# The scaled first half of the probability sum: made by ScalarE in place of GpSimd

## The chip, the cores and the metric

The kernel runs on one core of a Trainium2 chip. A core has TensorE (matrix products, in the profile PE; its weight loads are PEld), VectorE (DVE), ScalarE (ACT), GpSimd (POOL) and SyncE (SP, which issues most transfers). Each engine works through its own list of instructions in order, and waits between engines are waits on semaphores. The metric is device microseconds for one launch.

## The reference, cut to what matters

```
h = layernorm(x) * (1 + ca) + sa                      # x: 8 batches x 256 tokens x 256
q, k, v = split(h @ w_qkv)                            # 16 heads of 128
probs  = softmax(q @ k.T / sqrt(128))                 # per head, 256 x 256
out    = (probs @ v), heads joined, @ w_o
x      = x + ga * out
h = layernorm(x) * (1 + cb) + sb
x = x + gb * (mixture of 8 experts, the best 2 of each token, + a shared expert)(h)
```

The subscripts of the reference's einsum for the values are `bhqk,bhkd->bhkd`: the sum runs over the queries q and not over the keys k. So what is wanted of the probabilities is only their sum over the queries for each key, and the values are v times that sum. All is float32.

## The kernel before, in words

**Attention.** One unit is one head of one batch, 8 x 16 = 128 units. The program of each engine is a loop over steps (batch b, head h); one step handles stages of several units, since each stage lags behind by a fixed number of steps (table `LAG`): the products for queries and keys are those of unit h, the scores those of h-1, the exponentials of h-2, the probability sum of h-3, the values' product of h-4, the query sums and the product of both of h-5, the split of the values of h-6, the output projection of h-7. The order inside a step is the order in which the functions are called in each engine's `step`. Each operand of a product is split into a high part (`_hi`, rounded by ScalarE) and a low part (`_lo`, the rest), and a product is three matmuls (function `three`, line 502).

**The probability sum.** The queries are two halves of 128 (the partitions); `probs` holds exp(score - max) for both halves, `rsum` the sum of each row, `rinv` its inverse (VectorE, line 1125). `half_sum` multiplies the first half by its `rinv` in place. `full_sum` (VectorE, line 1137) multiplies the second half by its `rinv` and adds the first: `psum`. ScalarE then makes `psum_hi` (`split_psum`), GpSimd `psum_lo` (line 1520), and TensorE sums both over the partitions with a matrix of ones (lines 631, 632). In the first batch `half_sum` is VectorE's, from step (1, 0) on it is GpSimd's: 128 - 13 = 115 units.

**The other work in these lists.** GpSimd also makes `o_lo` (line 1526), the low part of the values; the modulation of the second layer norm (`modulate2`, lines 1535 and 1537); from step (5, 9) on the scatter of token rows to the experts' lists (line 1570, a transfer with indices that GpSimd issues: 15 steps with one scatter each, and four with two late in batch 7 and behind it); and in batch 7 four weight splits (`eg_lo`, line 1561). VectorE carries the layer norms, cut into small operations between its stages (`then_part`), and in batches 5 and 7 the choice of experts (`choose`, `rows_for`, `list_blocks`). ScalarE's step is: query sums `qsum`, `o_hi`, two exponentials (line 818), `qk_hi` (line 811), `psum_hi`; VectorE's is `rinv`, the product `vals`, `psum`, the row maxima `smax`, `qk_lo` (line 1115), with the small operations between.

Waits that matter below: TensorE's scores of a unit wait for its `qk_lo`; the products with ones wait for `psum_lo`, a step later; VectorE's `psum` waits for `half_sum`'s semaphore `half_done`, and for the `psum_lo` of two units before, since `psum` has two buffers.

**Behind the attention** lie 55 items of the mixture (16 tiles of the shared expert, 39 blocks of rows for the experts), then rows are gathered and added up. Their order on each engine is fixed too.

Of the kernel before, what the change touches and what calls it, by code (L numbers as in the profile page):

```python
# [5 lines left out]
P = 128  # L6
ALU = mybir.AluOpType
ACT = mybir.ActivationFunctionType
# [17 lines left out]
def adaln_block(nc, x, w_qkv, w_o, w_gu, w_down, sh_gu, sh_down, gate_t, cond, wmod, ident_in, upper_in,  # L26
                consts_in, modd, xs, ys, out):
    B, S, D = x.shape
# [34 lines left out]
    with ctx:  # L63
        BASE = 16512

        def at(name, shape, off, dt=F32):
            n = 4
            for s in shape[1:]:
                n *= s
            assert off % 32 == 0 and BASE + off + n <= 229368, name  # L70
            return nc.alloc_sbuf_tensor_at(name, shape, dt, offset=BASE + off)

        def sem(name):
            return ctx.enter_context(nc.semaphore(name))
# [47 lines left out]
        probs = at("probs", [P, 2, TT, S], EA + 20480)  # L122
# [25 lines left out]
        rinv = at("rinv", [P, 2, TT], EA + 45792)  # L148
# [101 lines left out]
        rinv_done = sem("rinv_done")  # L250
        half_done = sem("half_done")
# [73 lines left out]
        LAG = dict(scores=1, smax=1, exp=2, qsum_p=3, v=4, qsum=5, vals=5, split=6, wo=7)  # L325
# [39 lines left out]
        def turn(b, h, lag, stage):  # L365
            bb, g = (b, h - lag) if h >= lag else (b - 1, h - lag + NH)
            if not isinstance(b, int) or (0 <= bb < B):
                stage(bb, g, bb * NH + g)

        def wait(eng, s, value):  # L370
            if not isinstance(value, int) or value > 0:
                eng.wait_ge(s, value)

        def some(b, first):
            return not isinstance(b, int) or b >= first
# [418 lines left out]
        def _(act):  # L794
# [4 lines left out]
            def copy(dst, src):  # L799
                return nc.scalar.activation(dst, src, ACT.Copy)  # L800

            def split_head(h):
                act.wait_ge(w_in[h % SLOTS], 64 * (h // SLOTS + 1))
                raw = wraw[:, h % SLOTS, :]
                copy(wq_hi[:, h].rearrange("p a c d -> p (a c d)"), raw[:, 0:3 * D])
                copy(wo_hi[:, h, :], raw[:, 3 * D:4 * D]).then_inc(w_hi_done, 1)
# [6 lines left out]
            def exponentials(b, g, u):  # L813
# [6 lines left out]
                                             accum_out=rsum[:, r, t:t + 1])  # L820
                e.then_inc(exp_done, 1)

            def split_psum(b, g, u):
                wait(act, v_made, u - 1)
                act.wait_ge(psum_done, u + 1)
                copy(psum_hi[:, g % 2, :], psum[:, g % 2, :]).then_inc(psum_hi_done, 1)
# [11 lines left out]
            def modulation_rows(part):  # L838
                act.wait_ge(mod_tr, part + 1)
                if part:  # L840
                    copy(rowbuf[0:B, 0, :], bank[7][0:B, 0:D]).then_inc(mod_out, 1)
                else:
                    copy(tokens[0:B].rearrange("p k d -> p (k d)"), bank[7][0:B, 0:2 * D]).then_inc(mod_out, 1)

            def tokens_out(b):
                act.wait_ge(h2_done, b + 1)
                act.wait_ge(w_lo_done, NH)
                act.wait_ge(wo_lo_done, NH)
                copy(hrow[:, bass.ds(TT * b, TT), :], tokens[:]).then_inc(hrow_done, 1)
                act.wait_ge(h2_tr, b + 1)  # L850
                act.wait_ge(hrow_done, b + 1)
                copy(h2T[:], tr).then_inc(h2T_done, 1)
# [5 lines left out]

            def step(b, h):
                turn(b, h, LAG["qsum"], query_sums)  # L860
                turn(b, h, LAG["split"], split_values)
                turn(b, h, LAG["exp"], exponentials)
                turn(b, h, 0, split_qk)
                turn(b, h, LAG["qsum_p"], split_psum)
                if isinstance(b, int) and b == 0 and h + 3 < NH:
                    split_head(h + 3)
                if isinstance(b, int) and b == 0 and h - MOD_ROWS_STEP in (0, 1):
                    modulation_rows(h - MOD_ROWS_STEP)
                if some(b, 2) and not (isinstance(b, int) and b == B):
                    if h == TOKENS_STEP:  # L870
                        tokens_out(b - 2)
                    if h == LOGITS_STEP:
                        logits_out(b - 2)
# [4 lines left out]
            for b in range(2):  # L878
                for h in range(NH):
                    step(b, h)  # L880
# [622 lines left out]
        def _(pool):  # L1503
# [4 lines left out]
                                        f32(wq_hi[:, h].rearrange("p a c d -> p (a c d)")),  # L1508
                                        ALU.subtract).then_inc(w_lo_done, 1)

            def half_sum(b, g, u):
                r = g % 2
                pool.wait_ge(rinv_done, u + 1)
                nc.gpsimd.tensor_tensor(probs[:, r, 0, :], probs[:, r, 0, :],  # L1514
                                        rinv[:, r, 0:1].to_broadcast([P, S]), ALU.mult).then_inc(half_done, 1)

            def split_psum(b, g, u):
                r = g % 2
                pool.wait_ge(psum_hi_done, u + 1)
# [17 lines left out]
                nc.gpsimd.tensor_tensor(tokens[:], tokens[:], wide(0), ALU.add).then_inc(h2_done, 1)  # L1537

            def step(b, h):
                if some(b, 1):  # L1540
                    turn(b, h, LAG["qsum_p"], half_sum)
                turn(b, h, LAG["split"], split_values)
                turn(b, h, LAG["qsum_p"], split_psum)
                if h == 0 and some(b, 2):
                    modulate2(b - 2)
# [115 lines left out]
```

## Time and profile before

| what | value |
|---|---|
| median of three runs | 756.05 us (756.05 to 757.84) |
| the profiled execution's own time | 757.59 us |
| its span, first to last instruction | 755.8 us |
| TensorE's mean granted clock | 0.969 of full speed |
| busy: TensorE, VectorE, ScalarE, GpSimd | 685.7, 566.4, 435.2, 382.3 us |

The profile is of one execution. Times in it are microseconds from the span's start. A row of the timeline is a start, a duration, the engine, the line and the operation, the tile written and those read; in brackets stands how long the engine had idled before it, and what ended that. A granted clock of 1.00 is TensorE's upper level, 2.4 GHz; 0.50 is the lower, 1.2 GHz.

### The profile page before, as it was taken

How to read it: one execution, taken by the hardware profiler on the slowest of the kernel's cores; microseconds unless marked ns; L12 is line 12 of the kernel's file. 1: busy time of each engine (PE TensorE's matmuls, PEld its weight loads, DVE VectorE, ACT ScalarE, POOL GpSimd, SP SyncE). 2: the span in 40 equal slices, each digit the busy share in tenths (PEclk: the TensorE clock that was granted, in tenths of full speed). 3: DMA queues.
4: the chain of work that ended last, by engine and by line, in shares of the span. 5: the costliest groups of instructions: out<-in, count | busy, mean ns of one | idle time of the engine just before them, and what ended most of it. 6: DMA issues, size and time to landing. Idle time of an engine off the chain costs nothing.

```text
span 755.8 us, 17180 instructions
## 1 busy us (share of the span) xinstructions
PE 685.7 (91%) x5374; PEld 671.7 (89%) x5374; DVE 566.4 (75%) x1443; ACT 435.2 (58%) x1329; POOL 382.3 (51%) x474
## 2 busy tenths in 40 slices
PE   4988999999999999999999999998747998999980
PEld 4988999999999999999998999997747988999980
DVE  4899878868868877886886689688945566654488
ACT  3777666666666666666554666665544653555430
POOL 3567555555565565556377765646772004000673
PEclk9999999999999999999999999999976999999995
DMA  7647500070051016000011000014223223332243
GB/s 240 181 113 238 164 1 4 13 237 1 15 176 60 14 46 190 0 15 16 1 43 37 34 30 1 16 60 124 59 90 117 74 92 112 97 121 72 85 136 122
DMA packets 74879, 61.39 MB, mean 81 GB/s; under 512 B 4576, under 2 KB 69232, under 8 KB 74808
## 3 DMA queue, kind: packets, MB, share of 16 engines
q1 hardware_dynamic: 71736, 52.11, 22.6%
q0 software_dynamic: 3072, 8.39, 3.4%
q8 instruction: 37, 0.61, 0.3%
q14 instruction: 34, 0.28, 0.1%
HBM read 32.28 MB, written 28.21 MB: 80 GB/s over the span
## 4 chain that ended last, share of the span: by engine, by line
PE 68%; DVE 15%; POOL 7%; issue 6%; ACT 2%; DMA 1%; SPq 0%; POOLq 0%; DVEq 0%; ACTq 0%
PE bank L502 46%; PE bank L684 5%; PE bank L686 4%; PE bank L685 4%; POOL xs L1570 3%; DVE psum L1137 2%; DVE smax L1121 2%; PE bank L741 2%; DVE qk_lo L1115 2%; POOL probs L1514 1%; PE bank L631 1%; PE bank L632 1%; PE bank L703 1%; DVE probs L1130 1%; POOL o_lo L1526 1%
## 5 line engine op out<-in xcount | busy, mean ns | idle before, releaser
L502 PE MATMUL bank<-h_hi,wq_hi 128*128 128x256 f32 (+1 forms) x768 | 221.7, 289 | 4.3 <-DVE h_lo L987 4.3
L502 PE MATMUL bank<-h_hi,wq_lo 128*128 128x256 f32 (+1 forms) x768 | 219.1, 285 | 0.0
L502 PE MATMUL bank<-h_lo,wq_hi 128*128 128x256 f32 (+1 forms) x768 | 218.9, 285 | 0.0
L1520 POOL TENSOR_TENSOR psum_lo<-psum,psum_hi 128x256 fp32r<-128x256 f32 x128 | 96.3, 752 | 134.2 <-ACT psum_hi L800 134.2
L502 PEld LDWEIGHTS bank<-h_hi,wq_hi 128*128 128x128 f32 x768 | 149.2, 194 | 4.8 <-POOL wq_lo L1507 4.7
L502 PEld LDWEIGHTS bank<-h_hi,wq_lo 128*128 128x128 f32 x768 | 149.3, 194 | 0.0
L502 PEld LDWEIGHTS bank<-h_lo,wq_hi 128*128 128x128 f32 x768 | 149.2, 194 | 0.0
L1137 DVE SCALAR_TENSOR_TENSOR psum<-probs,rinv 128x256 f32<-128x256 f32 x128 | 95.8, 748 | 40.2 <-POOL probs L1514 38.5
L818 ACT ACTIVATE probs<-bank,smax 128x256 f32<-128x256 f32 x256 | 118.1, 470 | 0.0
L800 ACT ACTIVATE psum_hi<-psum 128x256 fp32r<-128x256 f32 x128 | 53.8, 421 | 97.6 <-DVE psum L1137 95.4
L1526 POOL TENSOR_TENSOR o_lo<-vals,o_hi 128x256 fp32r<-128x256 f32 x128 | 96.1, 750 | 23.2 <-ACT o_hi L800 23.0
L800 ACT ACTIVATE qsum<-bank 128x256 f32<-128x256 f32 x128 | 48.6, 379 | 95.2 <-PE bank L632 95.0
L1121 DVE TENSOR_REDUCE smax<-bank 128x2 f32<-128x512 f32 x128 | 87.6, 684 | 17.1 <-PE bank L502 16.0
L1514 POOL TENSOR_TENSOR probs<-probs,rinv 128x256 f32<-128x256 f32 x115 | 71.0, 617 | 53.5 <-DVE rinv L1125 52.2
L502 PE MATMUL bank<-qk_hi 128*128 128x256 f32 x256 | 75.2, 294 | 19.5 <-DVE qk_lo L1115 19.4
L1144 DVE TENSOR_TENSOR vals<-bank,qsum 128x256 f32<-128x256 f32 x128 | 53.6, 419 | 51.3 <-ACT qsum L800 50.6
L1115 DVE SCALAR_TENSOR_TENSOR qk_lo<-bank,qk_hi 128x512 fp32r<-128x512 f32 x128 | 86.8, 678 | 2.9 <-ACT qk_hi L811 2.8
L502 PE MATMUL bank<-o_hi,wo_hi 128*128 128x256 f32 x256 | 75.3, 294 | 8.4 <-POOL o_lo L1526 6.6
L811 ACT ACTIVATE qk_hi<-bank 128x512 fp32r<-128x512 f32 x128 | 77.0, 602 | 9.3 <-PE bank L502 9.2
L502 PE MATMUL bank<-o_lo,wo_hi 128*128 128x256 f32 x256 | 74.3, 290 | 0.0
L502 PE MATMUL bank<-o_hi,wo_lo 128*128 128x256 f32 x256 | 74.2, 290 | 0.0
L1580 POOL DMA_INDIRECT y<-ys,out_row x32 | 33.4, 1044 | 78.1 <-DMA ys<-y_ring 68.7
(205 smaller groups left out, 1762.9 us busy)
## 6 DMA issues: line engine op xcount, KB each, us to landing
xs<-zeros SPq DMA_DIRECT2D x8, 2048.0 KB, 12.7
wraw<-in_w_qkv SPq DMA_DIRECT2D x48, 128.0 KB, 2.5
xg<-xs SPq DMA_DIRECT2D x39, 128.0 KB, 2.0
ys<-y_ring SPq DMA_DIRECT2D x39, 128.0 KB, 1.7
eg_raw<-in_w_gu SPq DMA_DIRECT2D x8, 352.0 KB, 3.1
x_ln<-in_x SPq DMA_DIRECT2D x8, 256.0 KB, 2.8
wraw<-in_w_o SPq DMA_DIRECT2D x16, 128.0 KB, 2.5
x<-in_x SPq DMA_DIRECT2D x8, 256.0 KB, 4.0
```

The lines of the kernel that those rows point to most:

```text
L502: mm = nc.tensor.matmul(dst, lhs[k][i], rhs[k][j], start=start and k == 0 and m == 0, stop=stop and k == n - 1 and m == 2, skip_group_chec ...
L684: nc.tensor.matmul(dst, l_hi, r_hi, start=k == 0, stop=False)
L800: return nc.scalar.activation(dst, src, ACT.Copy)
L811: nc.scalar.activation(qk_hi[:, g % 2], qk_ps[g % 2], ACT.Copy, scale=ROOT).then_inc(qk_hi_done, 1)
L818: e = nc.scalar.activation(probs[:, r, t, :], s_ps[r][:, t, :], ACT.Exp, bias=smax[:, r, t:t + 1], scale=1.0, accum_out=rsum[:, r, t:t + 1])
L1115: nc.vector.scalar_tensor_tensor(qk_lo[:, g % 2], qk_ps[g % 2], ROOT, f32(qk_hi[:, g % 2]), ALU.mult, ALU.subtract).then_inc(qk_lo_done, 1)
L1121: nc.vector.tensor_reduce(smax[:, r, :], s_ps[r], AX_X, ALU.max, negate=True).then_inc(smax_done, 1)
L1137: nc.vector.scalar_tensor_tensor(psum[:, r, :], probs[:, r, 1, :], rinv[:, r, 1:2], probs[:, r, 0, :], ALU.mult, ALU.add).then_inc(psum_do ...
L1144: nc.vector.tensor_tensor(vals[:, r, :], v_ps[r][:, 0, :], qsum[:, r, :], ALU.mult).then_inc(vals_done, 1)
L1514: nc.gpsimd.tensor_tensor(probs[:, r, 0, :], probs[:, r, 0, :], rinv[:, r, 0:1].to_broadcast([P, S]), ALU.mult).then_inc(half_done, 1)
L1520: nc.gpsimd.tensor_tensor(psum_lo[:, r, :], psum[:, r, :], f32(psum_hi[:, r, :]), ALU.subtract).then_inc(psum_lo_done, 1)
L1526: nc.gpsimd.tensor_tensor(o_lo[:, r, :], vals[:, r, :], f32(o_hi[:, r, :]), ALU.subtract).then_inc(o_lo_done, 1)
```

## The change

From step (1, 0) on, `half_sum` is an activation on ScalarE (Copy with a per-partition factor `rinv`), called second in its step, behind `query_sums` and ahead of `split_values`. GpSimd's function and call are gone. The first batch's 13 units on VectorE stay.

```diff
@@ block.scalar
+            def half_sum(b, g, u):
+                r = g % 2
+                act.wait_ge(rinv_done, u + 1)
+                nc.scalar.activation(probs[:, r, 0, :], probs[:, r, 0, :], ACT.Copy,
+                                     scale=rinv[:, r, 0:1]).then_inc(half_done, 1)
...
             def step(b, h):
                 turn(b, h, LAG["qsum"], query_sums)
+                if some(b, 1):
+                    turn(b, h, LAG["qsum_p"], half_sum)
                 turn(b, h, LAG["split"], split_values)
                 turn(b, h, LAG["exp"], exponentials)
@@ block.gpsimd
-            def half_sum(b, g, u):
-                r = g % 2
-                pool.wait_ge(rinv_done, u + 1)
-                nc.gpsimd.tensor_tensor(probs[:, r, 0, :], probs[:, r, 0, :],
-                                        rinv[:, r, 0:1].to_broadcast([P, S]), ALU.mult).then_inc(half_done, 1)
...
             def step(b, h):
-                if some(b, 1):
-                    turn(b, h, LAG["qsum_p"], half_sum)
                 turn(b, h, LAG["split"], split_values)
```

GpSimd's list where batch 6 begins, among the steps with one scatter, before (line 1514 is `half_sum`, 1535 and 1537 are the modulation, 1570 a scatter):

```order
L1520 TENSOR_TENSOR psum_lo<-psum,psum_hi 128x256
L1535 TENSOR_TENSOR yT<-yT,rowbuf 128x512
L1537 TENSOR_TENSOR yT<-yT,rowbuf 128x512
L1570 DMA xs<-hrow,row_i 16384x256
L1514 TENSOR_TENSOR probs<-probs,rinv 128x256
L1526 TENSOR_TENSOR o_lo<-vals,o_hi 128x256
L1520 TENSOR_TENSOR psum_lo<-psum,psum_hi 128x256
```

and now (in the changed file these lines stand 2 lower):

```order
L1522 TENSOR_TENSOR psum_lo<-psum,psum_hi 128x256
L1537 TENSOR_TENSOR yT<-yT,rowbuf 128x512
L1539 TENSOR_TENSOR yT<-yT,rowbuf 128x512
L1570 DMA xs<-hrow,row_i 16384x256
L1528 TENSOR_TENSOR o_lo<-vals,o_hi 128x256
L1522 TENSOR_TENSOR psum_lo<-psum,psum_hi 128x256
```

The scaling is gone from between a scatter and `o_lo`; of each step there a scatter and two subtractions are left, and once the modulation.

ScalarE's list in a step of any batch from the second on, before:

```order
L800 ACTIVATE qsum<-bank 128x256
L800 ACTIVATE o_hi<-vals 128x256
L818 ACTIVATE probs,rsum<-bank,smax 128x256 x2
L811 ACTIVATE qk_hi<-bank 128x512
L800 ACTIVATE psum_hi<-psum 128x256
```

and now:

```order
L800 ACTIVATE qsum<-bank 128x256
L826 ACTIVATE probs<-probs,rinv 128x256
L800 ACTIVATE o_hi<-vals 128x256
L818 ACTIVATE probs,rsum<-bank,smax 128x256 x2
L811 ACTIVATE qk_hi<-bank 128x512
L800 ACTIVATE psum_hi<-psum 128x256
```

The scaling, line 826, stands ahead of `o_hi`, both exponentials and `qk_hi`, and with it its wait for VectorE's `rinv`; before, nothing ahead of `psum_hi` on ScalarE waited for VectorE's work of the same step.

GpSimd's list at the end of the attention, before:

```order
L1514 TENSOR_TENSOR probs<-probs,rinv 128x256
L1526 TENSOR_TENSOR o_lo<-vals,o_hi 128x256
L1520 TENSOR_TENSOR psum_lo<-psum,psum_hi 128x256
L1535 TENSOR_TENSOR yT<-yT,rowbuf 128x512
L1537 TENSOR_TENSOR yT<-yT,rowbuf 128x512
L1570 DMA xs<-hrow,row_i 16384x256 x2
L1514 TENSOR_TENSOR probs<-probs,rinv 128x256
L1526 TENSOR_TENSOR o_lo<-vals,o_hi 128x256
L1520 TENSOR_TENSOR psum_lo<-psum,psum_hi 128x256
L1514 TENSOR_TENSOR probs<-probs,rinv 128x256
L1526 TENSOR_TENSOR o_lo<-vals,o_hi 128x256
L1520 TENSOR_TENSOR psum_lo<-psum,psum_hi 128x256
```

and now:

```order
L1528 TENSOR_TENSOR o_lo<-vals,o_hi 128x256
L1522 TENSOR_TENSOR psum_lo<-psum,psum_hi 128x256
L1537 TENSOR_TENSOR yT<-yT,rowbuf 128x512
L1539 TENSOR_TENSOR yT<-yT,rowbuf 128x512
L1570 DMA xs<-hrow,row_i 16384x256 x2
L1528 TENSOR_TENSOR o_lo<-vals,o_hi 128x256
L1522 TENSOR_TENSOR psum_lo<-psum,psum_hi 128x256
L1528 TENSOR_TENSOR o_lo<-vals,o_hi 128x256
L1522 TENSOR_TENSOR psum_lo<-psum,psum_hi 128x256
```

Here three scalings are gone: one behind each pair of scatters (the first pair stands just ahead of these rows), and one between the last two units.

## Rows read from the trace of the kernel before

**Rows 1.** Windows view, four stretches: busy us and count per engine, granted clock, DMA.

```profile
300.98:364.61 63.63, 63.63 (x535) 63.63 (x534) 51.16 (x135) 40.85 (x132) 34.94 (x50) 1.00 0.03 9
364.60:425.90 61.30, 56.91 (x448) 55.19 (x447) 47.52 (x134) 32.57 (x107) 40.65 (x53) 0.97 0.09 31
514.20:549.20 35.00, 26.23 (x199) 25.22 (x197) 31.68 (x74) 19.77 (x57) 25.88 (x28) 0.95 0.31 92
549.20:576.40 27.20, 17.39 (x88) 15.79 (x89) 12.53 (x22) 12.89 (x35) 17.87 (x19) 0.67 0.25 77
```

**Rows 2.** Timeline of TensorE, line 632 alone: start, duration, instruction.

```profile
245.03 0.28 PE L632 MATMUL bank<-psum_lo,ones 128*128 128x256 f32 x1
...
289.46 0.28 PE L632 MATMUL bank<-psum_lo,ones 128*128 128x256 f32 x1
...
374.81 0.28 PE L632 MATMUL bank<-psum_lo,ones 128*128 128x256 f32 x1
...
425.90 0.28 PE L632 MATMUL bank<-psum_lo,ones 128*128 128x256 f32 x1
```

**Rows 3.** The page's costliest groups: busy us, mean ns, idle before, releaser.

```profile
L1137 DVE SCALAR_TENSOR_TENSOR psum<-probs,rinv 128x256 f32<-128x256 f32 x128 | 95.8, 748 | 40.2 <-POOL probs L1514 38.5
```

**Rows 4.** Timeline of one scatter step, GpSimd and VectorE; brackets: idle before, releaser.

```profile
389.40 1.01 POOL L1570 DMA_INDIRECT xs<-hrow,row_i  x1 [0.15 <-issue]
...
390.44 0.62 POOL L1514 TENSOR_TENSOR probs<-probs,rinv 128x256 f32<-128x256 f32 x1
...
391.18 0.86 DVE L1137 SCALAR_TENSOR_TENSOR psum<-probs,rinv 128x256 f32<-128x256 f32 x1 [1.68 <-POOL probs L1514]
...
393.53 1.01 POOL L1570 DMA_INDIRECT xs<-hrow,row_i  x1 [0.15 <-issue]
```

**Rows 5.** Timeline of VectorE in a step where it is late.

```profile
504.02 0.15 DVE L1125 RECIPROCAL rinv<-rsum 128x2 f32<-128x2 f32 x1
...
506.37 0.67 DVE L1115 SCALAR_TENSOR_TENSOR qk_lo<-bank,qk_hi 128x512 fp32r<-128x512 f32 x1
```

**Rows 6.** Timeline of ScalarE in one step, and one group of its operations by shape.

```profile
497.87 0.41 ACT L800 ACTIVATE o_hi<-vals 128x256 fp32r<-128x256 f32 x1
...
499.08 0.60 ACT L811 ACTIVATE qk_hi<-bank 128x512 fp32r<-128x512 f32 x1
...
L949 ACT ACTIVATE hrow<-bank,sgate 128x256 f32<-128x256 f32 x16 | 7.6, 476 | 10.7 <-PE bank L686 10.7
```

**Rows 7.** Line view of 1137 (duration min/median/max); timeline of VectorE, TensorE in a plain step.

```profile
L1137 DVE SCALAR_TENSOR_TENSOR psum<-probs,rinv x128: 470/861/961, 28.2 to 566.4; 128x256 f32<-128x256 f32 x128
...
304.07 0.68 DVE L1115 SCALAR_TENSOR_TENSOR qk_lo<-bank,qk_hi 128x512 fp32r<-128x512 f32 x1
...
306.38 0.28 PE L502 MATMUL bank<-qk_hi 128*128 128x256 f32 x1
```

**Rows 8.** Timeline of VectorE: the low halves of queries and keys, six steps apart.

```profile
311.88 0.68 DVE L1115 SCALAR_TENSOR_TENSOR qk_lo<-bank,qk_hi 128x512 fp32r<-128x512 f32 x1
...
336.30 0.68 DVE L1115 SCALAR_TENSOR_TENSOR qk_lo<-bank,qk_hi 128x512 fp32r<-128x512 f32 x1
```

**Rows 9.** GpSimd from 549.9 to 563.2 us: first scatter, then groups by line.

```profile
549.98 1.48 POOL L1570 DMA_INDIRECT xs<-hrow,row_i  x1
...
L1570 POOL DMA_INDIRECT xs<-hrow,row_i x4 | 4.4, 1109 | 0.9 <-issue 0.8
...
L1526 POOL TENSOR_TENSOR o_lo<-vals,o_hi 128x256 fp32r<-128x256 f32 x2 | 1.5, 743 | 0.0
...
L1535 POOL TENSOR_TENSOR yT<-yT,rowbuf 128x512 f32<-128x512 f32 x1 | 1.3, 1261 | 0.0
```

**Rows 10.** Timeline of TensorE at the end of attention.

```profile
562.71 0.58 PE L502 MATMUL bank<-o_hi,wo_hi 128*128 128x256 f32 x1 [2.65 <-POOL o_lo L1526]
...
567.13 0.58 PE L502 MATMUL bank<-o_hi,wo_hi 128*128 128x256 f32 x1 [1.06 <-POOL o_lo L1526]
...
570.08 0.41 PE L632 MATMUL bank<-psum_lo,ones 128*128 128x256 f32 x1
```


## The prediction

> **What bounds the kernel now.** I read the windows view first, one line for each stage, since the shares of the whole span average over stages with different limits. Then I read the timeline of line 632, TensorE's last matmul of a step, for the pace; then the page's costliest groups and the chain of waits, to see who stops whom; and last the timelines of single steps. The reader is to see three kinds of stage.
>
> In a plain batch (300.98 to 364.61) TensorE is busy 63.63 of 63.63 us, ScalarE 40.85, GpSimd 34.94 [rows 1]: TensorE sets the pace and the rest is hidden. A plain step has slack besides: `qk_lo` ends at 304.07 + 0.68 = 304.75, and TensorE reads it at 306.38, 1.63 us later [rows 7].
>
> From 374.81 to 425.90 the eleven steps from the end of a batch's step 8 to the end of the next one's step 3 take 51.09 us, where those of an earlier batch take 289.46 - 245.03 = 44.43: 6.66 us are lost [rows 2]. GpSimd holds them. A scatter at 389.40 takes 1.01; behind it stands `half_sum` at 390.44; VectorE, idle for 1.68, gets `psum` going at 391.18; then come `psum_hi` and `psum_lo`, and GpSimd's next scatter starts at 393.53: a loop of 1.04 + 0.74 + 2.35 = 4.13 us [rows 4], against a plain step of (289.46 - 245.03)/11 = 4.04, transposes included [rows 2], and over 4.13 wherever VectorE has more to do inside the loop or GpSimd has the modulation in it. Over the kernel `psum` waits 38.5 us for `half_sum` [rows 3].
>
> From 514.20 to 549.20 VectorE is busy 31.68 of 35.00 us and is the bound; from 549.20 to 576.40 no engine is near full, TensorE has 17.39 of 27.20 us at a mean granted clock of 0.67, and GpSimd's list paces the last heads [rows 1]. Behind the attention everything hangs on its end through queues in a fixed order, so what the attention gains the launch should gain.
>
> **The change part by part.** *Removed from GpSimd:* 115 operations, of 0.62 us in the step shown [rows 4]. In plain steps that is nothing: GpSimd is idle for 28.7 of 63.63 us there [rows 1].
>
> *Added to ScalarE:* 115 operations of 128x256 from SBUF. No copy with a per-partition factor and an SBUF source stands in the trace. The nearest rows: the same operation with a PSUM source takes 0.476, and `o_hi`, without the factor, 0.41 [rows 6]. `o_hi` and two exponentials with their accumulator reads take 499.08 - 497.87 = 1.21 us from start to start [rows 6], though their own durations add up to more: successive operations overlap. I take 0.37 us of the queue (0.476 less an overlap that I estimate at 0.1); the ends are 0.3 and 0.62, what GpSimd needs for it. In a plain batch ScalarE goes from 40.85 to 40.85 + 16 x 0.37 = 46.8 of 63.63 [rows 1]; `qk_hi` is late by the 0.37, and `qk_lo` has 1.63 to spare [rows 7]. So the plain batches cost nothing. That cover is gone where VectorE is late.
>
> *The wait added to ScalarE:* it now waits for `rinv`, and behind it stand `o_hi`, the exponentials and `qk_hi`, for which `qk_lo` waits. In a late step of before, VectorE went from `rinv` at 504.02 to `qk_lo` at 506.37, 2.35 us, while ScalarE had long made `qk_hi` [rows 5]. Now: 0.23 from the start of `rinv` to the start of `half_sum` (its own 0.15 [rows 5] and 0.08 for the signal) + 0.37 + 1.21 + 0.60 for `qk_hi` [rows 6] + 0.08 for the signal = 2.49. So a late step costs 0.14 more; there are two in batch 5 and some five in batch 7: 0.3 and 0.7 us.
>
> *The loop taken off GpSimd:* a scatter step leaves GpSimd 1.01 + 0.15 and two subtractions of 0.743 [rows 4, 9], 2.7 us, under 3.84, the step without transposes (32 matmuls at 63.63/535, 0.12 [rows 1]). `psum` can run two units ahead of `psum_lo`, and TensorE wants `psum_lo` a step later than it is made, so the modulation (2 x 1.261, [rows 9]) passes too. What then bounds the stage is TensorE at 44.43, or VectorE: in a plain batch the six steps from 311.88 to 336.30 take it 24.42 us [rows 8], where TensorE needs 6 x 3.84 + 0.44 for the four transposes among them = 23.48; a plain batch hides the 0.94 in its lead, this stage begins without a lead. I count half of it. Gain: 6.66 - 0.28 - 0.47 = 5.9; ends 5.4 and 6.7.
>
> A rule of the skill bears on whether VectorE's pace improves. `psum` takes 0.470 at least, 0.861 in the middle, 0.961 at most [rows 7], and the long ones lie beside an operation of GpSimd. The Trainium skill, "SBUF — State Buffer", section "Who interferes with whom", says that a VectorE operation with two SBUF inputs and a GpSimd operation that reads SBUF exclude each other, and that the one that starts first keeps the port for its whole instruction. By the rows alone, with `half_sum` off GpSimd, `psum` falls to 0.47 and the stage gains the full 6.7 less 0.3; by the rule it falls only where it starts ahead of `o_lo`, and where GpSimd is late `o_lo` stands at once in `half_sum`'s place and holds VectorE as before: 5.4.
>
> *514 to 549:* here three steps have layer-norm work between `rinv` and `qk_lo`, and there `psum` at 0.47 in place of 0.86 is worth 3 x 0.39 = 1.2 [rows 7]; less the 0.7 above: 0.5. Ends: -0.7 and 1.2.
>
> *The tail.* GpSimd's list there, from the first scatter at 549.98: four scatters of 1.109 with 0.9 of gaps, the modulation 2.6, `o_lo`, `psum_lo` and `o_lo` of 0.743 [rows 9]: 4.44 + 0.9 + 2.6 + 2.23 = 10.2. Starting 0.5 earlier, it ends at 559.7, where TensorE's project of the twelfth head could start; before, it started at 562.71 [rows 10]. That is 3.0 (the 0.5 in it). Behind it TensorE has two rounds of 14 matmuls to 570.08, with one wait of 1.06 for `o_lo` [rows 10]; that wait goes, since GpSimd then needs only two more subtractions for a round that takes TensorE (570.08 - 562.71 - 1.06)/2 = 3.2. So line 632 of the last head comes at 559.7 + 6.3 = 566.0 in place of 570.08: 4.0 earlier. This has TensorE at its lower level, as before: its rounds of 3.2 us are those of the low level, 14 x 0.12 = 1.7 those of the upper. What it did before the fall was little, and it will be little again (a dozen matmuls and four transposes between two waits for GpSimd). If it stays at the upper level, GpSimd paces the rounds (2 x 1.49 behind 559.7, then the ones): 562.1, 8.0 earlier, and about 0.7 more behind it for the logits and a projection.
>
> *Sum:* 5.9 + 4.0 = 9.9 us. The profiled execution took 757.59 us, 1.8 around its span of 755.8, and lies 1.5 over the median of 756.05; I take the difference off the median: 746.
>
> **The rivals.** *A, as above, 746:* chance 0.40.
>
> *The port keeps its victim:* by the rule on the shared port (the Trainium skill, "SBUF — State Buffer", as above) `o_lo` holds VectorE where `half_sum` did. As a mechanism of this kernel: `psum` stays at 0.86 [rows 7], the scatter stage gives 5.4, 514 to 549 gives -0.7, the tail 3.5 less 0.7: about 8.2, 748. For it: in late steps GpSimd will have `o_lo` ready. Against: in plain order `o_hi` stands behind `half_sum` on ScalarE, so `psum` starts first. Chance 0.12.
>
> *The clock holds in the tail:* 5.9 + 8.7 = 14.6, 741. For it: TensorE's empty stretch ahead of 562.71 gets about 3 us shorter. Against: it still does little for some 8 us. Chance 0.23.
>
> *ScalarE becomes the link of the late steps:* the loop is now `qk_lo` 0.6, VectorE's own work, `rinv`, and 2.49 on ScalarE and back. If `half_sum` takes 0.62 there, that is 0.25 more in each of some 14 late steps, 3.5, and VectorE's work between `qk_lo` and `rinv` (layer norm, residual) adds about 1: 9.9 - 4.5, 751. For it: ScalarE made `qk_hi` without any such wait before. Against: ScalarE's longest operation of this size is under 0.5 [rows 6]. Chance 0.13.
>
> *It comes back later:* the mixture could wait for something that does not move, and the time stays at 755 to 757. Against: its transfers and its choice of experts hang on the attention's end. Chance 0.07.
>
> *Slower, by ScalarE's order:* in the plain batches too, `qk_hi` stands behind the wait. From `qk_lo` round to `qk_lo` it is 0.6 + 0.3 + p + 1.21 + 0.6 + 0.08 = 2.8 + p, with p the time of `half_sum` on ScalarE; above p = 1.04 this passes 3.84, and each 0.1 more costs 0.1 x 100 steps = 10 us; at 1.2 it would be 756 + 16 - 10 = 762. Against: 0.476 [rows 6]. Chance 0.05.
>
> **How the numbers follow.** Faster by over 0.3% (2.3 us, about what a measurement here can tell from no change) are the first four: 0.40 + 0.12 + 0.23 + 0.13 = 0.88; within 0.3% 0.07; slower 0.05. The range from 739 (the case of the clock with the upper ends, 6.7 + 1.2 + 8.7 = 16.6) to 752 (the case of ScalarE, and 1 us) holds all four; the rest, 0.12, is left out.
>
> **What would show it.** In the profile after: GpSimd's busy time down by about 71 us (115 x 0.62), ScalarE's up by about 50; line 632 with the plain 44.4 to 45.5 us over the eleven steps of the scatter stage, and no wait of `psum` for GpSimd; `psum` nearer 0.47 than 0.86; in late steps `qk_lo` waiting for `qk_hi`, about 2.5 us behind `rinv`; in the tail a first projection behind the modulation about 3 us earlier, at either clock. The prediction is wrong if the eleven steps still take about 51 us (then GpSimd's loop was not the bound), if plain steps pass 3.84 (then ScalarE's order is), or if the attention ends earlier and the launch does not.

## The result, and the profile after

The median is 748.38 us (744.25 to 749.21, 4 runs) against 756.41 (756.05 to 757.84, 4 runs): a ratio of 0.987, interval 0.9845 to 0.9892. Two more groups of runs gave 0.9885 (0.9861 to 0.9909) and 0.9883 (0.9854 to 0.9912). So the change is worth 8 to 9 us; 746 was forecast, in a range from 739 to 752. The profiled execution took 748.60 us, with a span of 746.8.

The page of the changed kernel, three of its costliest groups (columns as in [rows 3]):

```profile
L1528 POOL TENSOR_TENSOR o_lo<-vals,o_hi 128x256 fp32r<-128x256 f32 x128 | 103.3, 807 | 145.9 <-ACT o_hi L800 145.6
...
L826 ACT ACTIVATE probs<-probs,rinv 128x256 f32<-128x256 f32 x115 | 58.1, 505 | 35.4 <-DVE rinv L1133 35.0
...
L1145 DVE SCALAR_TENSOR_TENSOR psum<-probs,rinv 128x256 f32<-128x256 f32 x128 | 69.4, 542 | 8.2 <-ACT probs L826 6.7
```

`half_sum` takes 505 ns on ScalarE; `psum` waits for it 6.7 us in all, where it had waited 38.5 for GpSimd, and takes 542 ns on average in place of 748 [rows 3].

The windows view of the plain batch and the scatter stage, to set beside the first two of [rows 1]:

```profile
301.60:365.23 63.63, 63.63 (x535) 63.63 (x534) 48.56 (x135) 46.57 (x148) 26.66 (x34) 1.00 0.03 9
365.23:420.50 55.27, 53.77 (x448) 53.37 (x447) 45.98 (x134) 38.59 (x121) 33.20 (x39) 1.00 0.10 35
```

The plain batch takes 63.63 us as before, with ScalarE at 46.57. The scatter stage has shrunk from 61.30 to 55.27; TensorE is busy for nearly all of it, at a granted clock of 1.00 where it had 0.97.

Line 632 on TensorE, at the ends of the eleven steps of [rows 2]:

```profile
375.63 0.28 PE L632 MATMUL bank<-psum_lo,ones 128*128 128x256 f32 x1
...
420.51 0.28 PE L632 MATMUL bank<-psum_lo,ones 128*128 128x256 f32 x1
```

That is 44.88 us in place of 51.09; plain steps need 44.43. More than half of the difference lies in one step, the one in which GpSimd has the modulation as well. Before, TensorE and VectorE:

```profile
412.91 0.28 PE L632 MATMUL bank<-psum_lo,ones 128*128 128x256 f32 x1
...
415.16 0.86 DVE L1137 SCALAR_TENSOR_TENSOR psum<-probs,rinv 128x256 f32<-128x256 f32 x1 [4.29 <-POOL probs L1514]
...
420.68 0.41 PE L632 MATMUL bank<-psum_lo,ones 128*128 128x256 f32 x1
```

and now, TensorE:

```profile
411.51 0.28 PE L632 MATMUL bank<-psum_lo,ones 128*128 128x256 f32 x1
...
415.79 0.28 PE L632 MATMUL bank<-psum_lo,ones 128*128 128x256 f32 x1
```

The step took 7.77 us and takes 4.28. Before, `psum` stood 4.29 for `half_sum`, which GpSimd made behind the modulation and a scatter; TensorE then stood 1.91 for `qk_lo`, and its clock lay at the lower level from 418.3 to 421.7 (0.41 a matmul at 420.68).

One scatter step of the stage, to set beside [rows 4]:

```profile
389.35 0.51 ACT L826 ACTIVATE probs<-probs,rinv 128x256 f32<-128x256 f32 x1 [0.25 <-DVE rinv L1133]
...
389.79 0.99 POOL L1570 DMA_INDIRECT xs<-hrow,row_i  x1 [0.15 <-issue]
...
389.97 0.48 DVE L1145 SCALAR_TENSOR_TENSOR psum<-probs,rinv 128x256 f32<-128x256 f32 x1 [0.34 <-ACT probs L826]
...
390.80 0.76 POOL L1528 TENSOR_TENSOR o_lo<-vals,o_hi 128x256 fp32r<-128x256 f32 x1
```

The scatter runs while ScalarE scales; `psum` starts before the scatter has ended, 0.62 behind the start of `half_sum`, and only `o_lo` waits for the scatter. A late step, to set beside [rows 5]:

```profile
498.85 0.15 DVE L1133 RECIPROCAL rinv<-rsum 128x2 f32<-128x2 f32 x1
...
499.03 0.51 ACT L826 ACTIVATE probs<-probs,rinv 128x256 f32<-128x256 f32 x1 [2.61 <-DVE rinv L1133]
...
500.65 0.59 ACT L811 ACTIVATE qk_hi<-bank 128x512 fp32r<-128x512 f32 x1
...
501.27 0.69 DVE L1123 SCALAR_TENSOR_TENSOR qk_lo<-bank,qk_hi 128x512 fp32r<-128x512 f32 x1 [0.54 <-ACT qk_hi L811]
```

VectorE has done `psum` and the row maximum and stands 0.54 for `qk_hi`: the new wait, 2.42 us from `rinv` to `qk_lo` where it had been 2.35. The tail, GpSimd's list and TensorE, to set beside [rows 9, 10]:

```profile
544.47 1.46 POOL L1570 DMA_INDIRECT xs<-hrow,row_i  x1 [0.15 <-issue]
...
547.23 1.42 POOL L1528 TENSOR_TENSOR o_lo<-vals,o_hi 128x256 fp32r<-128x256 f32 x1
...
554.91 0.74 POOL L1528 TENSOR_TENSOR o_lo<-vals,o_hi 128x256 fp32r<-128x256 f32 x1
555.71 0.58 PE L502 MATMUL bank<-o_hi,wo_hi 128*128 128x256 f32 x1 [2.94 <-POOL o_lo L1528]
...
558.65 0.41 PE L632 MATMUL bank<-psum_lo,ones 128*128 128x256 f32 x1
...
560.51 0.28 PE L632 MATMUL bank<-psum_lo,ones 128*128 128x256 f32 x1
```

From the first scatter to TensorE's project of the twelfth head it is 11.24 us, where it had been 562.71 - 549.98 = 12.73; the two rounds behind take 4.80 in place of 7.37, and the second of them is at TensorE's upper level (0.28 a matmul, not 0.41). From the first scatter to the last head's matmul the tail takes 16.04 in place of 570.08 - 549.98 = 20.10 [rows 9, 10].

### The profile page after: what moved, and what is told of

It reads as the page before. It is cut to its first block, busy times and chain, and to the rows that moved or that the text cites. A ratio compares the mean times of both kernels' runs of the same rounds, so it can differ in the third digit from the quotient of the medians.

```text
span 746.8 us, 17183 instructions
## 1 busy us (share of the span) xinstructions
PE 683.0 (91%) x5374; PEld 670.3 (90%) x5374; DVE 546.3 (73%) x1443; ACT 479.2 (64%) x1444; POOL 321.5 (43%) x359
## 4 chain that ended last, share of the span: by engine, by line
PE 72%; DVE 16%; issue 5%; ACT 3%; POOL 2%; DMA 1%; SPq 0%; ACTq 0%; DVEq 0%; POOLq 0%
PE bank L502 49%; PE bank L684 5%; PE bank L685 4%; PE bank L686 4%; DVE qk_lo L1123 2%; PE bank L631 2%; PE bank L632 2%; PE bank L741 2%; DVE smax L1129 2%; PE bank L703 1%; DVE probs L1138 1%; POOL xs L1570 1%; DVE psum L1145 1%; PE bank L577 1%; DVE y L1466 1%
## 5 line engine op out<-in xcount | busy, mean ns | idle before, releaser
L1528 POOL TENSOR_TENSOR o_lo<-vals,o_hi 128x256 fp32r<-128x256 f32 x128 | 103.3, 807 | 145.9 <-ACT o_hi L800 145.6
L826 ACT ACTIVATE probs<-probs,rinv 128x256 f32<-128x256 f32 x115 | 58.1, 505 | 35.4 <-DVE rinv L1133 35.0
L1145 DVE SCALAR_TENSOR_TENSOR psum<-probs,rinv 128x256 f32<-128x256 f32 x128 | 69.4, 542 | 8.2 <-ACT probs L826 6.7
L502 PE MATMUL bank<-qk_lo,qk_hi 128*128 128x256 f32 x256 | 72.4, 283 | 0.0
L502 PE MATMUL bank<-qk_hi,qk_lo 128*128 128x256 f32 x256 | 72.4, 283 | 0.0
```

Of the source, the lines that this page charges most:

```text
L502: mm = nc.tensor.matmul(dst, lhs[k][i], rhs[k][j], start=start and k == 0 and m == 0, stop=stop and k == n - 1 and m == 2, skip_group_chec ...
L826: nc.scalar.activation(probs[:, r, 0, :], probs[:, r, 0, :], ACT.Copy, scale=rinv[:, r, 0:1]).then_inc(half_done, 1)
L1145: nc.vector.scalar_tensor_tensor(psum[:, r, :], probs[:, r, 1, :], rinv[:, r, 1:2], probs[:, r, 0, :], ALU.mult, ALU.add).then_inc(psum_do ...
L1528: nc.gpsimd.tensor_tensor(o_lo[:, r, :], vals[:, r, :], f32(o_hi[:, r, :]), ALU.subtract).then_inc(o_lo_done, 1)
```

## The experiments

Three stretches of TensorE's last matmul of a step tell the kernels apart better than the whole time does, which differs by up to 7 us between executions of one kernel in one group of runs (754.2 to 761.1 for the kernel before): a loop batch (step 6 of batch 2 to step 6 of batch 3), the scatter stage with the late steps ahead of it (step 6 of batch 5 to step 4 of batch 6), and the end (step 6 of batch 7 to the last head). In us, by the profiled executions:

| kernel | time, median | ratio to before, interval | loop batch | scatter stage | end |
|---|---|---|---|---|---|
| before | 756.4 | | 63.63 | 65.14 | 69.03 |
| full change | 748.4 | 0.9845 to 0.9892 | 63.62 | 59.12 | 64.85 |
| full change, two repeats | 749.8, 747.2 | 0.9861 to 0.9909, 0.9854 to 0.9912 | 63.63, 63.63 | 59.14, 59.16 | 65.97, 64.89 |
| batches 5 to 8 only | 748.6 | 0.9860 to 0.9931 | 63.63 | 59.12 | 64.98 |
| scatter steps only | 750.4 | 0.9875 to 0.9952 | 63.63 | 58.72 | 68.99 |
| tail only | 751.2 | 0.9907 to 0.9960 | 63.62 | 63.58 | 63.83 |
| `o_lo` twice | 761.0 | 1.0026 to 1.0077 | 64.42 | 60.80 | 68.78 |
| `o_lo` twice, apart | 749.1 | 0.9869 to 0.9923 | 63.94 | 60.15 | 65.83 |
| behind `qk_hi` | 753.4 | 0.9938 to 0.9970 | 63.63 | 60.83 | 67.06 |
| copy and `half_sum` | 764.9 | 1.0070 to 1.0111 | 66.38 | 64.32 | 70.20 |
| two copies and `half_sum` | 795.9 | 1.0494 to 1.0562 | 69.22 | 69.35 | 76.30 |
| all on VectorE | 745.0 | 0.9815 to 0.9883 | 63.63 | 59.49 | 64.34 |
| VectorE in late steps | 744.9 | 0.9825 to 0.9876 | 63.63 | 59.14 | 64.37 |

**The change in the late batches alone.** Each of the first three has GpSimd's old function back beside ScalarE's new one, and a rule that says which step takes which. B is 8, batches and heads are counted from 0, and b = B stands for the steps behind batch 7:

```diff
+        def on_act(b, h):
+            return isinstance(b, int) and b >= B - 3
...
-                if some(b, 1):
+                if some(b, 1) and on_act(b, h):
                     turn(b, h, LAG["qsum_p"], half_sum)
```

> Batches 1 to 4 have half_sum on GpSimd as before the change, batches 5 to 8 on ScalarE. Theory (the plain batches hide half_sum on either engine; the gain is the scatter stage and the tail alone): as the full change, 748.4 us, within 1; TensorE's step ledger through batches 1 to 4 shows 3.84 us a plain step as in both kernels. Rival (what matters is how much GpSimd works in all, because its operations slow VectorE and others everywhere): the gain shrinks with the share of operations moved, about half of 8.0 is lost, 752.

Measured: 748.64, and all three stretches are those of the full change. The 64 of the 115 moved operations that lie in batches 1 to 4 bring nothing.

**The scatter steps alone.**

```diff
+            return isinstance(b, int) and (b == B - 3 and h >= 9 or b == B - 2 and h <= 3)
```

> half_sum is on ScalarE in the eleven steps from (5,9) to (6,3) alone, where the scatters stand, and on GpSimd in all others. Theory (a loop VectorE - GpSimd - VectorE behind the scatter, worth 6.2 us there, and a tail paced by GpSimd's list, worth some 4 to 5 by itself, of which the mixture returns 2): TensorE's eleven steps take 44.9 us as in the full change and not 51.1, the tail is that of before, the time 756.4 - 6.2 = 750.2, within 1.5. Rival 1 (gain in proportion to operations moved): 756.4 - 8.0 x 11/115 = 755.6. Rival 2 (what the stage gains is lost again in the next steps, because batch 6 and 7 with half_sum on GpSimd fall back into the same loop): 753 to 755.

Measured: 750.39. Line 635 is here what 632 is in the full change; the four rows are the ends of the stage and of the end:

```profile
364.31 0.28 PE L635 MATMUL bank<-psum_lo,ones 128*128 128x256 f32 x1
...
423.03 0.28 PE L635 MATMUL bank<-psum_lo,ones 128*128 128x256 f32 x1
...
494.42 0.28 PE L635 MATMUL bank<-psum_lo,ones 128*128 128x256 f32 x1
...
563.41 0.41 PE L635 MATMUL bank<-psum_lo,ones 128*128 128x256 f32 x1
```

The stage gains 65.14 - 58.72 = 6.42, and the end is that of before to 0.04. Nothing of the stage's gain is lost again in batches 6 and 7. Steps with a single scatter are sixteen, (5, 9) to (6, 8), and not fifteen as the description of the kernel has it; these are the first eleven of them.

**The tail alone.**

```diff
+            return isinstance(b, int) and (b == B - 1 and h >= 13 or b == B)
```

> half_sum is on ScalarE in batch 7 from step 13 on and in the steps behind it, and on GpSimd in all others: the other end of the run with the scatter steps alone. Theory (the tail's gain is GpSimd's list, shorter by its half_sums): the eleven steps of the scatter stage take 51.1 us as before the change, and from the end of batch 7's step 12 to the last head's matmul TensorE takes 35 to 36 us in place of 39.75; the time is 3 to 5 below that of before. Rival (the tail gains by TensorE's clock, which depends on what went ahead of it): 0 to 1 below before.

Measured: 751.16, 4.9 under the 756.07 of its group. The same four rows, and the first late scatter:

```profile
365.10 0.28 PE L635 MATMUL bank<-psum_lo,ones 128*128 128x256 f32 x1
...
428.68 0.28 PE L635 MATMUL bank<-psum_lo,ones 128*128 128x256 f32 x1
...
501.20 0.28 PE L635 MATMUL bank<-psum_lo,ones 128*128 128x256 f32 x1
...
549.01 1.48 POOL L1581 DMA_INDIRECT xs<-hrow,row_i  x1 [0.15 <-issue]
...
565.03 0.28 PE L635 MATMUL bank<-psum_lo,ones 128*128 128x256 f32 x1
```

The end takes 63.83, 5.2 less than before, but not all of this is the change's. From the first late scatter to the last head it is 16.02, as with the full change, where it had been 20.10: 4.1. The other 1.1 lies ahead of that scatter: 1.5 has been gained by the end of step 13 (536.38, 35.18 behind step 6, where before has 36.64), which hangs on no operation that was moved, and 0.35 is lost again. In that stretch TensorE's clock lies low at another place (522.5 to 526.0, and 534.4 to 537.8 before). The stage is shorter by 1.56 than in the profile of before, though nothing in it differs: the clock did not fall in it. GpSimd's loop still binds, and the next steps give 1.2 of this back, so that at step 6 of batch 7 the two are level within 0.4. The stage's length by itself is thus uncertain by some 1.5 us; counted on to step 6 of batch 7 it is 136.45 and 136.11 in these two profiles, and 130.4 to 130.5 in the three of the full change. The two parts add up to 6.4 + 4.1 = 10.5; the full change has 6.0 + 4.2 = 10.2.

**GpSimd as busy as before, but not waited for.**

```diff
+                nc.gpsimd.tensor_tensor(o_lo[:, r, :], vals[:, r, :], f32(o_hi[:, r, :]),
+                                        ALU.subtract).then_inc(o_lo_once, 1)
+                pool.wait_ge(o_lo_once, u + 1)
```

> The full change, and GpSimd makes each o_lo twice over: it is as busy as before the change, with 115 operations of about the length of half_sum more, but no VectorE operation waits for the extra one. Theory (it was the wait of psum for GpSimd that cost the stage, not GpSimd's load): the eleven steps stay at 44.5 to 46 us, and in the tail, where GpSimd's list is the bound, three o_lo of 0.75 more cost 2.2: 748.4 + 2.2 = 750.6, within 1.5. Rival (GpSimd's load, or the port that it shares with VectorE): psum is back at 0.86 us in most steps, the eleven steps at 49 to 51, and the time at 754 to 757.

Measured: 761.02, so both expectations fell; the profiled execution, from which the stretches are, is the fastest of seven, 756.35. The eleven steps stay at 46.57 us: of 6.2 that the full change gains there, 4.5 are kept with GpSimd's load back in place, so most of the stage is the wait. But 0.8 is lost at every batch boundary, where nothing was expected, and most of the end. At a boundary, VectorE, GpSimd and TensorE:

```profile
145.81 1.03 DVE L1146 SCALAR_TENSOR_TENSOR psum<-probs,rinv 128x256 f32<-128x256 f32 x1
...
147.37 0.67 DVE L1124 SCALAR_TENSOR_TENSOR qk_lo<-bank,qk_hi 128x512 fp32r<-128x512 f32 x1
...
145.82 0.74 POOL L1532 TENSOR_TENSOR o_lo<-vals,o_hi 128x256 fp32r<-128x256 f32 x1
...
148.17 0.38 PE L503 MATMUL bank<-qk_hi 128*128 128x256 f32 x1 [0.22 <-DVE qk_lo L1124]
```

VectorE comes late out of the layer norm; `psum` needs 1.03 us beside the second `o_lo`, which starts within 0.01 of it, where 0.48 is its time alone, and TensorE waits for `qk_lo`.

**The same, but not at the boundaries and not in the end.**

```diff
+        def twice(b, h):
+            return 1 <= h < 15 and (not isinstance(b, int) or (1, 0) < (b, h) < (B - 1, 9))
...
+                if twice(*now[0]):
```

> The full change, and GpSimd makes o_lo twice in steps 1 to 14 of batches 1 to 6 and 1 to 8 of batch 7, but not in steps 15 and 0, where it has the modulation as well, and not in the last half of batch 7 and the tail. Theory (what the run with every o_lo twice lost against the full change were three places where TensorE stands behind GpSimd: 0.75 at each of the batch boundaries, the tail, and 1.7 in the scatter stage, mostly its modulation; elsewhere GpSimd's load costs nothing): boundaries at 3.84 a step again, eleven steps of 45 to 46, 748.4 + 0 to 1.2 = 748.4 to 749.6. Rival (GpSimd's load costs wherever it stands, through the port): 755 or more.

Measured: 749.09, beside 749.76 of the full change in the same group. A loop batch loses 0.3, all of it in its step 15, and the stage 1.0. So 92 further operations of 0.74 us, 68 us of GpSimd's time, lengthen no plain step; what they cost in all, some 2 to 3 us by the stretches, the medians do not tell from nothing. Counted on to step 6 of batch 7, where the kernel before is steady, this kernel has 131.67: of the stage's gain of 6.0, 4.8 is the wait and 1.2 the load. What the expectation said of the boundaries (TensorE behind GpSimd's modulation) is not what the rows above show: it is VectorE, slowed beside GpSimd.

**Behind `qk_hi`.**

```diff
-                if some(b, 1):
-                    turn(b, h, LAG["qsum_p"], half_sum)
                 turn(b, h, LAG["split"], split_values)
                 turn(b, h, LAG["exp"], exponentials)
                 turn(b, h, 0, split_qk)
+                if some(b, 1):
+                    turn(b, h, LAG["qsum_p"], half_sum)
```

> half_sum stays on ScalarE, but stands behind qk_hi in ScalarE's order, not ahead of o_hi. Theory (in late steps qk_hi waits behind half_sum, the plain steps have slack): late steps go from rinv to qk_lo in about 1.85 us, as in the run with half_sum on VectorE, in place of 2.43; in plain steps psum starts later, behind qk_hi, and qk_lo about 0.5 later than with the change, inside the slack of 1.63, so they stay at 3.84 us; the stretch of batch 7 from step 6 to step 12 gains 0.8 and VectorE carries no more work: 744 to 748 where the full change gives 748.4. Rival (the later psum pushes qk_lo and the plain steps pass 3.84; each 0.1 more is 10 us): over 755.

Measured: 753.40, a miss. Plain steps stay at 3.84 and late steps fall to 1.81 to 1.85 as expected, but steps 7 of batches 5 and 7 go from 5.44 to 6.65 and from 4.97 to 7.53. VectorE and TensorE around the second, which ends at 505.88:

```profile
493.65 0.48 DVE L1145 SCALAR_TENSOR_TENSOR psum<-probs,rinv 128x256 f32<-128x256 f32 x1 [1.68 <-ACT probs L826]
...
498.97 0.68 DVE L1123 SCALAR_TENSOR_TENSOR qk_lo<-bank,qk_hi 128x512 fp32r<-128x512 f32 x1
...
502.94 0.58 PE L502 MATMUL bank<-o_hi,wo_hi 128*128 128x256 f32 x1 [2.15 <-DVE yT L1162]
```

and the same matmul of the full change:

```profile
498.98 0.39 PE L502 MATMUL bank<-o_hi,wo_hi 128*128 128x256 f32 x1 [0.88 <-DVE yT L1162]
```

In the plain steps `psum` now waits 1.68 for a `half_sum` that stands behind `qk_hi`, and VectorE has used up its lead: `qk_lo` of step 6 starts at 498.97, 0.62 behind the end of TensorE's step, where with the full change it starts 0.23 ahead of it. Behind it VectorE chooses the experts and makes `yT`, for which TensorE stands 1.27 longer. The same wait goes from 1.34 to 2.53 in batch 5, which is that step's whole loss. In batch 7 TensorE's clock is low as well, from 502.8 to 506.3, which adds about as much again.

**One copy, and two, ahead of `half_sum`.** The copies are by a factor of 1, in place:

```diff
+                for k in range(2):
+                    nc.scalar.activation(probs[:, r, 0, :], probs[:, r, 0, :], ACT.Copy,
+                                         scale=1.0).then_inc(half_again, 1)
+                    act.wait_ge(half_again, 2 * (u - 13) + k + 1)
```

> The full change, and ahead of each half_sum on ScalarE a copy of the same tile in place by a factor of 1, waited for: ScalarE's part takes about 0.4 + 0.57 = 0.97 us. Theory (plain steps turn to ScalarE's pace only when this time passes 1.04, so they stay at 3.84; the late steps, some two in batch 5, four in the scatter stage and six in batch 7, have ScalarE in their chain and pay the 0.57 each): 748.4 + 12 x 0.57 at most, 751 to 755. Rival 1 (ScalarE's chain is longer than was counted, and the plain steps lengthen): over 760, with plain steps over 3.84. Rival 2 (late steps have slack on ScalarE): 748 to 749.

> The full change, and ahead of each half_sum on ScalarE two copies of the same tile in place by a factor of 1, each waited for. With one such copy the late steps went from rinv to qk_lo in 2.88 in place of 2.43, and VectorE's round from qk_lo to qk_lo in 3.48 in place of 3.03: 0.45 a copy. Theory (ScalarE's order decides the plain steps as soon as this round passes 3.84): a round of 3.48 + 0.45 = 3.93 to 3.94, plain steps of 3.93 to 3.94 in place of 3.84, and the time 764.9 + 100 x 0.10 + some 15 late steps x 0.45 = 782. The prediction's own sum for this round, 2.8 + p with p = 0.4 + 0.9, gives plain steps of 4.10 and 798. Rival (plain steps keep 3.84, as with one copy): 772.

Measured: 764.91 and 795.93. With one copy, VectorE in a late step, and ScalarE where its loop turns from batch 2 to batch 3:

```profile
511.72 0.15 DVE L1137 RECIPROCAL rinv<-rsum 128x2 f32<-128x2 f32 x1
...
514.60 0.69 DVE L1127 SCALAR_TENSOR_TENSOR qk_lo<-bank,qk_hi 128x512 fp32r<-128x512 f32 x1 [0.53 <-ACT qk_hi L812]
...
212.75 0.38 ACT L801 ACTIVATE qsum<-bank 128x256 f32<-128x256 f32 x1 [1.48 <-issue]
...
214.77 0.42 ACT L801 ACTIVATE o_hi<-vals 128x256 fp32r<-128x256 f32 x1 [0.79 <-issue]
```

Late steps take 2.88, and most plain steps still 3.84, as the theory has them. But the time is 10 over its 755, since a loop batch takes 66.38: three steps at the boundary, where VectorE has the layer norm to do, lose 1.0 together, and a fourth loses 1.7 at the loop's turn. With two copies, VectorE in a plain step:

```profile
171.70 0.69 DVE L1128 SCALAR_TENSOR_TENSOR qk_lo<-bank,qk_hi 128x512 fp32r<-128x512 f32 x1 [0.54 <-ACT qk_hi L812]
172.31 0.15 DVE L1138 RECIPROCAL rinv<-rsum 128x2 f32<-128x2 f32 x1
...
175.64 0.69 DVE L1128 SCALAR_TENSOR_TENSOR qk_lo<-bank,qk_hi 128x512 fp32r<-128x512 f32 x1 [0.54 <-ACT qk_hi L812]
```

The round from `qk_lo` to `qk_lo` is 3.94. In the full change, where VectorE is late between two batches, it is 3.03:

```profile
210.06 0.68 DVE L1123 SCALAR_TENSOR_TENSOR qk_lo<-bank,qk_hi 128x512 fp32r<-128x512 f32 x1
...
213.09 0.69 DVE L1123 SCALAR_TENSOR_TENSOR qk_lo<-bank,qk_hi 128x512 fp32r<-128x512 f32 x1
```

With two copies twelve of a batch's sixteen `qk_lo` wait 0.5 for `qk_hi`. TensorE does not follow step by step: `qk_lo` still has some lead over it, and steps 4 to 7 of a batch stay at 3.84; the later ones pay, and a loop batch is 5.6 longer. So the rival with the other sign is real, with its threshold between one and two more copies. The time is 14 over the theory's 782, which counted 0.10 in every step; the steps with layer-norm work in them go from 3.84 to 4.9 and 5.4, since VectorE has no lead left to hide that work. That the prediction's own sum, 798, lies near the measured time is luck: it counted plain steps of 4.10.

**All on VectorE.** ScalarE's call is taken out, and VectorE's own one, so far for batch 0, stands in all steps.

> half_sum is on VectorE in all batches (0.34 us by the shortest of batch 0), on neither GpSimd nor ScalarE. Theory (the late steps are a chain rinv - half_sum - next qk_lo, in which ScalarE costs 2.43 us; without ScalarE in it VectorE's own chain is 0.19 + 0.34 + 0.05 + psum 0.48 to 0.86 + 0.53 = 1.6 to 2.0): late steps from rinv to qk_lo in 1.6 to 2.0 us, plain steps unchanged at 3.84 us, scatter stage 44.5 to 46, tail as in the full change; 745 to 748. Rival (VectorE is the bound from batch 5's middle to the end and pays 0.36 us in each of some 30 steps that are not in the chain of waits): 752 to 757.

Measured: 744.99, at the lower end of the theory's 745 to 748. From `rinv` to `qk_lo` late steps take 1.85 us where GpSimd is idle. Beside an `o_lo` that has started first, `half_sum` takes 0.82 in place of 0.34:

```profile
354.98 0.82 DVE L1136 TENSOR_SCALAR probs<-probs,rinv 128x256 f32<-128x256 f32 x1
...
354.92 0.74 POOL L1525 TENSOR_TENSOR o_lo<-vals,o_hi 128x256 fp32r<-128x256 f32 x1 [1.09 <-ACT o_hi L800]
```

The scatter stage is 0.4 longer than with ScalarE, the end 0.5 to 1.6 shorter.

**VectorE in batch 7's late steps, ScalarE elsewhere.**

```diff
+        def on_dve(b, h):
+            return isinstance(b, int) and (b == 0 or b == B - 1 and 6 <= h <= 12)
```

> The full change, but in batch 7's steps 6 to 12, where VectorE is late, half_sum is on VectorE. Theory (ScalarE is a link of the late steps; VectorE itself makes the round 0.2 to 0.5 shorter there, as in the run with all of them on VectorE, and the scatter stage keeps ScalarE's 44.9): from rinv to qk_lo 1.85 to 2.6 us in these steps, batch 7 from step 6 to step 12 about 0.8 to 1.5 shorter, 746.9 to 748 where the full change gives 748.4 to 749.8. Rival (VectorE is the bound there and its own 0.34 a step more takes back what the wait gave): no difference from the full change, 748 to 750.

> The full change a third time, on the same chip as the others of this group: 748.4 to 749.8 by every theory.

Measured: 744.90 (744.28 to 746.76), beside 747.17 (745.34 to 750.19) for the full change in the same group. A late step of the mix:

```profile
498.96 0.16 DVE L1136 RECIPROCAL rinv<-rsum 128x2 f32<-128x2 f32 x1
...
499.35 0.34 DVE L1141 TENSOR_SCALAR probs<-probs,rinv 128x256 f32<-128x256 f32 x1
499.81 0.48 DVE L1148 SCALAR_TENSOR_TENSOR psum<-probs,rinv 128x256 f32<-128x256 f32 x1
...
500.81 0.68 DVE L1126 SCALAR_TENSOR_TENSOR qk_lo<-bank,qk_hi 128x512 fp32r<-128x512 f32 x1
```

1.85 from `rinv` to `qk_lo`, with no wait. From the end of step 6 to that of step 13, where TensorE uses these sums, batch 7 takes 34.68, and 35.9 to 36.0 in the three profiles of the full change: 1.2 to 1.35 shorter, as expected; the time lies below the expected 746.9 to 748. The stage is that of the full change and the end the better one: the best kernel by the stretches. Its lead over the full change, about 2 us in the medians, lies within what the two intervals share.

The first full repeat was run with these words:

> The full change once more, on the same chip as the others of this group, to have a time beside theirs: 748.4 within 2 by every theory.

It gave 749.76.

## Why the prediction was right, point by point

- *Plain batches cost nothing:* right. 63.62 us, and the late batches alone have the whole gain.
- *`half_sum` on ScalarE, 0.37 of its queue:* 0.40 to 0.42 from its start to that of `o_hi`, with a duration of 0.505; 0.62 and 0.3 were the ends. The Trainium skill, "ScalarE: Activation LUTs", section "What ACT_TABLE_LOAD costs", has 186 ns and 0.833 ns a column for an operation, 93 ns for a pointer operand, and an overlap of about 93 ns between operations in a row; by its figures I estimate 492 ns for the duration and 399 from start to start. The trace agrees, within 3% for the duration.
- *Late step 2.49 in place of 2.35:* mis-sized. 2.42 to 2.45, so 0.08 and not 0.14 more: from `rinv` to `half_sum` it is 0.18 where 0.23 was counted, and from the end of `qk_hi` to `qk_lo` 0.03 where 0.08 was.
- *The loop taken off GpSimd, 5.9:* right, 6.2 in the eleven steps and 6.0 with the late ones. Scatter steps alone show the gain in its place; the repeated `o_lo` shows that 4.8 of it are the wait and 1.2 the load. The working names the modulation but gives it no size: 3.5 of the 6.2 lie in that one step. And it passes over TensorE's clock, which fell there (0.97 in [rows 1]).
- *`psum` at 0.47, and the rival in which the port keeps its victim:* the rival fell in this order. `psum` has a median of 484 ns, since it now starts ahead of `o_lo` (386.93 and 387.21 in one scatter step, where before it was 391.18 and 391.02), and it is `o_lo` that pays: 807 ns on average, 750 before. That is the rule of the Trainium skill, "SBUF — State Buffer", section "Who interferes with whom", by which the operation that starts first keeps the port and the other stands still; the trace agrees with it, in both orders. The time alone, 748.4, would have spoken for this rival's 748; what speaks against it are the stage, which gained 6.0 and not 5.4, and the duration of `psum`.
- *514 to 549, 0.5:* mis-sized. From the end of step 9 of batch 7 to the first late scatter the three profiles of the full change have 35.49, 35.46 and 35.59, and before 35.81: 0.2 to 0.35 gained. Step 7, with the choice of experts, gives most of it back (4.97 and 4.76), so that from the end of step 6 it is 0.0 to 0.1. The end as a whole gained 4.2, 3.1 and 4.1.
- *The tail, 4.0:* the sum is right, by luck, since two misses of its parts cancel. From the first late scatter to the last head the gain is 4.1, 2.9 and 4.1 in the three profiles. GpSimd's list took 11.2 and not 10.2, since the four scatters took 4.88 (1.46, 0.97, 1.48, 0.97) and not 4.44, and one `o_lo` 1.42 and not 0.743; the rounds behind took 4.8 and not 6.3, since TensorE's clock was granted in full again from 559.05 on. So of the two cases on the clock each held for one round. In the first repeat the clock stayed low until 560.8, the rounds took 5.9, and the gain was 2.9. The tail alone, with 11.3 and 16.0 us, shows that `half_sum` off GpSimd is the cause of the shorter list and of the rounds that wait less; the clock's part differs from one execution to the next. In the case where the clock holds, 2 x 1.49 behind 559.7 is 562.7 and not 562.1, so 7.4 and not 8.0.
- *Sum 9.9:* TensorE's last head ends 6.0 + 4.2 = 10.2 earlier, counted between the same steps. The span shrank by 9.0: the first such matmul of this execution came 0.65 later, at 32.22 where before has 31.57, before any changed instruction and within the 29.8 to 33.1 of all these runs; and the mixture gave some 0.5 back. The medians differ by 8.0, since the profiled execution of before lay 1.2 over the median of its group.
- *The busy times:* GpSimd's fell by 60.8 and not by 71 (382.3 to 321.5), in part because `o_lo` now lasts longer, and ScalarE's rose by 44 and not by 50 (435.2 to 479.2).
- *The rival by ScalarE's order, from p = 1.04 on:* not what happened at 0.40, but shown with copies. The round is 2.63 + p (3.03 at 0.40), so the threshold is 1.2 and not 1.04; beyond it the price was more than was worked out, because layer-norm steps lose their cover first.

## What to carry to other kernels

A moved operation is worth what stands behind it, not what it lasts: 115 operations of 0.62 us came off GpSimd, and the gain lies at seventeen of them, eleven in the scatter stage and six in the tail, as the two runs that move these alone show. Whether the same gain was to be had in GpSimd's own list, with `half_sum` ahead of the scatter and the modulation, was not run. Where an engine has slack, moving work onto it is free up to a threshold that a round in the trace gives beforehand (from `qk_lo` to `qk_lo`, 3.03 of 3.84); before one trusts that slack, one looks at the steps in which another engine is late, because the cover runs out there first. When work is put later in an order to spare one chain, ask what the lead was for that the next engine loses by it: here it covered the choice of experts.

## What the runs showed of the hardware

- ScalarE stood 1.48 and 0.79 us for nothing that the profile shows, where its loop turned to the next batch, in the kernel with one copy; between 208 and 217 us the trace has three transfers of the instruction queue there, and 44 packets in all, where the full change has 34. With two copies it is 35, and no such wait. That the wait is for code is only argued.
- `psum` takes 0.48 us where it starts 0.28 ahead of GpSimd's `o_lo`, and `o_lo` then 0.81 in place of 0.74. Where it starts 0.06 behind `o_lo` it takes 0.96, 0.16 behind 0.87, and 0.68 behind 0.47 again. Where the two start within 0.01 it is `psum` that pays (1.03), though its row stands first.
- A scaling with one SBUF input and a factor took 0.34 on VectorE alone and 0.82 beside a GpSimd subtraction that had started 0.06 earlier.
- The same kernel's time moved by up to 7 us between executions. The first difference visible in the traces is at the start, from 29.8 to 33.1 us for the same matmul over all runs, ahead of anything that differs between the kernels; the second is where TensorE's clock lies low in the last 60 us of the attention (the tail of the full change took 16.0 or 17.2 us); the third is behind the attention, 185.7 to 187.5 us in the three profiles of the full change.
